# A metaformer layer on one core: normalised tokens go to channel order at once, and ACT's copies sum them for the gate

## Chip, core and metric

One core of one Trainium2 chip runs the whole kernel. The metric is the device time of one execution in microseconds (us), median of the runs. The engines are TensorE (PE, matmuls into PSUM, with its weight loads shown as PEld), VectorE (DVE), ScalarE (ACT), GpSimd (POOL, which here only issues indirect DMAs) and SyncE (SP, which issues the other DMAs). They run beside each other, each through its own queue in order, and wait for each other by semaphores.

## What is computed

For each of 32 images of 256 channels by 4096 tokens (64 x 64 places), all in float32:

```python
# conv branch
n = _ln_c(x)                                   # over the channels of a token
pooled = n.mean(axis=(2, 3))                   # a number a channel and image
h = relu(pooled @ w1.T + b1)
delta = 2 * sigmoid(einsum('koh,bh->bko', w2, h) + b2) - 1
# a, b: [1, 0] plus delta's even part, [1, 0] plus half its odd part, k = 0, 1
y = max over k of (n * a_k + b_k)
x = x + y
# feed-forward for the chosen half of the tokens
t = tokens of x;  z = _ln_t(t)
weights = z @ wr + br
idx = the 2047 tokens of highest weight
ffn = (gelu(z[idx] @ w1 + b1) @ w2 + b2) * weights[idx]
t = t + z + (ffn at idx)
```

## The kernel before

An image has 32 blocks of 128 tokens. T, of which there are three in SBUF, holds an image by token (partition = token of a block, 256 channels and 4 extra columns). X holds four chunks of 512 tokens by channel (partition = channel of a half, two halves), straight from x. An image passes through these stages, eight chunks of 512 tokens each where nothing else is said:

- LT loads the tokens into T. N1 takes the statistics of each token (bn_stats, L826), N1M turns them into a scale and an offset, NORM applies these in place on ACT (L661), four blocks a chunk.
- The mean over all tokens, for the gate: NORM on PE (L515) multiplies T by a column of ones, 16 matmuls of 512 columns in four column groups, into one PSUM bank; SUM copies it to SBUF on DVE (L844) and adds the partial rows with four small matmuls (L526); SE1 to SE4 are the gate's two small layers, ending in coef.
- CV on PE transposes a chunk of T to channel order, eight transposes of 128 x 128 into two PSUM banks (L475, the helper flip_block). CV on ACT reads the bank and writes the second branch (L678), CV on DVE reads the bank and takes the maximum with the first (L876) and adds it to X (L882). LX loads X.
- N2 transposes X back to tokens (PE L475, ACT L652 copies into T), computes the router's columns (L565, copied by ACT at L655, flattened at L503) and takes the second statistics (L833). N2M and TK select 2047 tokens in eight rounds of counting (L913, L918, PE L574, L795), RANK1 and RANK2 give each its place.
- ZS applies the second norm to all tokens, half the chunks on DVE (L851), half on ACT (L710). DO writes them out. SC scatters the chosen rows to a table in DRAM, one indirect DMA for each of the 32 blocks (L442).
- RL loads 512 chosen rows, four times; XN and XT normalise and transpose them (L688, L475) and split them into high and low parts (L695, L972). The FFN proper is 32 steps an image: six products of 128x512 of the first layer (L610), gelu on ACT (L723) and a cast to the high part (L729), the low part on DVE (L982), and, three steps later, six products of the second layer (L622). YT brings the result back to tokens (L703, L475, L965), and FS scatters it into the output (L454).

What runs when is written out by hand. The table AT gives for each stage and engine a step for each chunk, in steps of the FFN (0 to 31 is the image's own FFN, negative is before it; halves are the second half of a step). A period is 32 steps: the FFN of image b, with the later stages of b - 1 and the earlier ones of b + 1, b + 2 and b + 3 folded in at their step modulo 32; at one place they stand in the order of the table. Before image 0's FFN there are three periods without FFN work, behind image 31's one more for its end. Three periods are one turn of the loop of the device. On PE a step is: six products of the first layer, the jobs of the first half step, six products of the second layer, the jobs of the second half. On ACT: gelu, jobs, cast, jobs. PE's first layer in step s needs the gelu of step s - 2; gelu of step s needs the low part of step s - 2.

XT, YT, N2, CV, TK, RANK1 and NORM share three PSUM banks in a ring (aux_ps), in PE's order; PE waits in bank_of until the bank's last reader is done, for CV that is DVE's maximum (s_max).

The lines that the change touches: AT (L30 to L73), PE's jobs NORM, SUM, SE1 and CV (L508 to L549), bank_of (L477), ACT's CV (L671), DVE's set-up (L750 to L761), SUM, SE1 and CV (L842 to L883).

## Time and profile before

| | us |
|---|---|
| median of 3 runs | 4171.35 (4168.57 to 4171.62) |
| the profiled execution, whole | 4167.44 |
| its span, first to last instruction | 4165.6 |
| PE busy | 4012.1 (96%) |
| DVE busy | 3404.3 (82%) |
| ACT busy | 3201.2 (77%) |
| POOL busy | 1572.9 (38%) |

The profile is one execution. Busy is the union of an engine's instructions, so overlapping ones count once; the busy time of a group is the union within the group, and groups of one engine can overlap each other. L12 is line 12 of the kernel; a transposition always shows L475, and its tiles tell which job it is (psum<-ident,T is CV, psum<-ident,X is N2, psum<-ident,un is XT or YT). The start of an instruction is sharp, the end of a matmul is modelled. A wait is shown as "waiter <- awaited". PEclk is the share of the full TensorE clock, 2.4 GHz, that was granted.

### The profile page before, as it was taken

What the parts mean: (1) busy time and instruction counts of PE and PEld (TensorE: products, weight loads), DVE (VectorE), ACT (ScalarE), POOL (GpSimd) and SP (SyncE); (2) the same over time, 40 slices, a digit from 0 to 9 for tenths busy, and PEclk for the clock granted to TensorE, in tenths of its full rate; (3) what the DMA queues carried; (4) which work ended last, traced back from release to release, by engine and by line L of the source; (5) the groups of instructions that cost most, each with busy time, mean ns of one, the idle gap of its engine ahead of it and who ended that gap; (6) DMA issues with size and microseconds to landing.
All of it is one profiled execution on the core that took longest, in us unless ns stands there. A gap on an engine that the chain in (4) does not pass through costs nothing.

```text
span 4165.6 us, 85204 instructions
## 1 busy us (share of the span) xinstructions
PE 4012.1 (96%) x24900; PEld 3209.9 (77%) x24900; DVE 3404.3 (82%) x9230; ACT 3201.2 (77%) x5954; POOL 1572.9 (38%) x1541
## 2 busy tenths in 40 slices
PE   4499999999999999999999999999999999999998
PEld 2377778877778877778877788877778877777877
DVE  6788888888888888888888888888888888888753
ACT  3578878778878777878778878778878777878765
POOL 0333344433334443334443334443334443334441
PEclk8699999999999999999999999999999999999999
DMA  5445444445444445444445444445444445444330
GB/s 166 138 151 172 147 157 149 157 139 174 150 150 149 157 140 173 152 148 150 157 143 171 151 147 152 155 141 173 156 142 152 154 148 167 160 138 135 105 107 31
DMA packets 436235, 614.89 MB, mean 148 GB/s; under 512 B 42688, under 2 KB 314754, under 8 KB 435740
## 3 DMA queue, kind: packets, MB, share of 16 engines
q1 hardware_dynamic: 362012, 473.43, 35.7%
q0 software_dynamic: 73728, 135.56, 9.2%
q8 instruction: 226, 3.70, 0.4%
q14 instruction: 269, 2.20, 0.2%
HBM read 339.15 MB, written 337.64 MB: 162 GB/s over the span
## 4 chain that ended last, share of the span: by engine, by line
PE 86%; ACT 6%; DVE 4%; issue 3%; POOL 1%; SPq 0%; DMA 0%; POOLq 0%; DVEq 0%; ACTq 0%
PE psum L610 31%; PE psum L622 31%; PE psum L475 15%; ACT T L661 4%; PE psum L565 3%; PE psum L515 3%; POOL x_table L442 1%; ACT g L723 1%; PE psum L503 1%; PE psum L526 1%; DVE stats L826 1%; ACT g_hi L729 0%; DVE g_lo L982 0%; DVE above L913 0%; DVE T L851 0%
## 5 line engine op out<-in xcount | busy, mean ns | idle before, releaser
L454 POOL DMA_INDIRECT out<-rows x512 | 532.1, 1039 | 2029.3 <-DVE rows L965 1891.6
L442 POOL DMA_INDIRECT x_table<-T,index x1024 | 1039.6, 1015 | 560.1 <-issue 557.1
L723 ACT ACTIVATE g<-psum,fb 128x512 f32<-128x512 f32 x1024 | 704.3, 688 | 318.0 <-PE psum L610 206.3
L982 DVE TENSOR_TENSOR g_lo<-g,g_hi 128x512 fp32r<-128x512 f32 x1024 | 697.3, 684 | 255.8 <-ACT g_hi L729 206.3
L610 PE MATMUL psum<-xs_hi,w_hi 128*128 128x512 f32 x2048 | 850.9, 415 | 14.7 <-DVE xs_lo L972 5.7
L622 PE MATMUL psum<-g_hi,w_hi 128*128 128x512 f32 x2048 | 849.7, 415 | 1.3 <-ACT un L703 1.3
L610 PE MATMUL psum<-xs_lo,w_hi 128*128 128x512 f32 x2048 | 803.2, 392 | 0.0
L610 PE MATMUL psum<-xs_hi,w_lo 128*128 128x512 f32 x2048 | 801.2, 391 | 0.0
L622 PE MATMUL psum<-g_hi,w_lo 128*128 128x512 f32 x2048 | 801.1, 391 | 0.0
L622 PE MATMUL psum<-g_lo,w_hi 128*128 128x512 f32 x2048 | 799.8, 391 | 0.0
L729 ACT CAST g_hi<-g 128x512 fp32r<-128x512 f32 x1024 | 635.4, 620 | 14.9
L678 ACT ACTIVATE branch<-psum,coef 128x512 f32<-128x512 f32 x512 | 371.3, 775 | 227.3 <-PE psum L475 176.5
L661 ACT ACTIVATE T<-T,offset,rstd 128x256 f32<-128x256 f32 x1024 | 527.1, 594 | 0.0
L622 PEld LDWEIGHTS psum<-g_hi,w_hi 128*128 128x128 f32 x2048 | 385.2, 188 | 122.4 <-issue 54.9
L833 DVE BATCH_NORM_STATS2 stats<-T 128x6 f32<-128x256 f32 x1024 | 358.4, 412 | 145.4 <-ACT T L652 145.3
L610 PEld LDWEIGHTS psum<-xs_hi,w_hi 128*128 128x128 f32 x2048 | 387.3, 189 | 112.0 <-issue 24.5
L610 PEld LDWEIGHTS psum<-xs_lo,w_hi 128*128 128x128 f32 x2048 | 385.1, 188 | 84.9
L622 PEld LDWEIGHTS psum<-g_hi,w_lo 128*128 128x128 f32 x2048 | 384.4, 188 | 84.5
L610 PEld LDWEIGHTS psum<-xs_hi,w_lo 128*128 128x128 f32 x2048 | 387.0, 189 | 62.2
L622 PEld LDWEIGHTS psum<-g_lo,w_hi 128*128 128x128 f32 x2048 | 386.2, 189 | 62.0
L876 DVE SCALAR_TENSOR_TENSOR branch<-psum,coef,branch 128x512 f32<-128x512 f32 x512 | 361.9, 747 | 87.8 <-ACT branch L678 87.4
L882 DVE SCALAR_TENSOR_TENSOR X<-branch,coef,X 128x512 f32<-128x512 f32 x512 | 359.6, 743 | 0.0
(119 smaller groups left out, 5447.5 us busy)
## 6 DMA issues: line engine op xcount, KB each, us to landing
T<-x_tokens SPq DMA_DIRECT2D x256, 512.0 KB, 6.1
X<-x SPq DMA_DIRECT2D x256, 512.0 KB, 4.6
out<-T SPq DMA_DIRECT2D x256, 512.0 KB, 4.7
rows<-x_table SPq DMA_DIRECT2D x128, 520.0 KB, 3.9
x_table<-T,index POOLq DMA_INDIRECT x1024
out<-rows POOLq DMA_INDIRECT x512, 2.4
T<-ffn_w SPq DMA_DIRECT2D x2, 1024.0 KB, 6.5
cw<-conv_w SPq DMA_DIRECT2D x2, 128.0 KB, 4.2
```

What stands on the lines that cost most here:

```text
L442: pool.indirect_dma_start(x_table[q], IndirectOffsetOnAxis(ap=index[:, j:j + 1], axis=0), T[q][:, j, :], None, bounds_check=CHOSEN - 1, oo ...
L454: pool.indirect_dma_start(out, IndirectOffsetOnAxis(ap=row_id, axis=0), rows[k][:, i, 0:C], None, bounds_check=ROWS - 1, oob_is_err=False) ...
L475: return nc.tensor.matmul(out, src, ident[:], is_transpose=True, skip_group_check=True, **flags)
L610: m = nc.tensor.matmul(bank[:], w[:, half, h * P:(h + 1) * P], v[f % 2][:, half, :], start=(n == 0), stop=(n == 5))
L622: m = nc.tensor.matmul(y_ps[half][:], w[:, h, half * P:(half + 1) * P], v[:], start=(h == 0 and n == 0), stop=(h == HB - 1 and n == 2))
L661: a = nc.scalar.activation(row, row, ACT.Identity, bias=offset1[:, j:j + 1], scale=rstd[0][:, j:j + 1])
L678: nc.scalar.activation(branch[h][:], p.bank(job, h)[:], ACT.Identity, bias=coef[:, h, 3:4], scale=coef[:, h, 2:3]).then_inc(s_branch, 1)
L723: nc.scalar.activation(fresh[:], h_ps[s % 2][:], ACT.Gelu_apprx_tanh, bias=fb1[:, h:h + 1]).then_inc(s_g, 1)
L729: nc.scalar.copy(g_hi[s % HI_RING][:], fresh[:]).then_inc(s_ghi, 1)
L876: nc.vector.scalar_tensor_tensor(branch[h][:], p.bank(job, h)[:], coef[:, h, 0:1], branch[h][:], ALU.mult, ALU.max).then_inc(s_max, 1)
L882: nc.vector.scalar_tensor_tensor(at, branch[h][:], coef[:, h, 1:2], at, ALU.add, ALU.add).then_inc(s_x2, 1)
L982: nc.vector.tensor_tensor(g_lo[place(q, s, LO_RING)][:], g[place(q, s, G_RING)][:], g_hi[s % HI_RING][:].bitcast(F32), ALU.subtract).then_ ...
```

## The change

After NORM of a chunk, a new job XC follows: PE transposes the chunk to channel order (the eight transposes that CV had), and ACT copies both banks back over the same four blocks of T, two blocks for each half of the channels. Each copy gives the sum of its 512 numbers too (accum_out, into parts, 2 x 8 numbers a channel). PE's jobs NORM and SUM go, with DVE's SUM; pooled becomes a reduction of parts on DVE. CV has no PE job any more, and its ACT and DVE jobs read T in SBUF, not PSUM. A bank of XC is free when ACT has copied it. DVE's set-up of three small constants moves behind the moments of image 0. And AT has new steps for nearly all jobs.

```diff
-    ("RL", "SP"): (-3, 3, 11, 19),
-    ("XN", "ACT"): (-4, 4.5, 12.5, 20),
-    ("FS", "POOL"): (13.5, 23.5, 28.5, 28.5),
-    ("LX", "SP"): (-59, -56.5, -54, -51.5, -49, -46.5, -44, -41.5),
-    ("CV", "PE"): (-55, -51.5, -48.5, -48, -47, -41.5, -40, -38.5),
-    ("CV", "ACT"): (-54.5, -52, -48.5, -48.5, -47.5, -42, -40.5, -39),
-    ("CV", "DVE"): (-53, -51, -48, -48, -46, -41.5, -39.5, -38),
-    ("N2", "PE"): (-52.5, -50, -47.5, -45, -42.5, -39, -37, -35),
-    ("N2", "ACT"): (-52.5, -50, -48.5, -45, -42.5, -39.5, -37, -35.5),
-    ("N2", "DVE"): (-52, -49.5, -47, -45, -42.5, -37.5, -36, -35),
-    ("DO", "SP"): (-23.5, -22, -20.5, -19, -17.5, -16, -14.5, -13),
-    ("SC", "POOL"): (-18.5, -18.5, -18.5, -18.5, -18.5, -18.5, -12.5, -12.5),
-    ("LT", "SP"): (-92.5, -90.5, -88.5, -86.5, -84.5, -82.5, -80.5, -78.5),
-    ("N1", "DVE"): (-88.5, -87, -82, -82, -77.5, -77.5, -77.5, -76),
-    ("N1M", "DVE"): (-73, -71),
-    ("NORM", "ACT"): (-70.5, -69.5, -67, -65.5, -65.5, -63.5, -59.5, -59),
-    ("NORM", "PE"): (-58,),
-    ("SUM", "DVE"): (-58,),
-    ("SUM", "PE"): (-57.5,),
-    ("SE1", "DVE"): (-57.5,),
-    ("SE1", "PE"): (-57,),
-    ("SE1", "ACT"): (-56.5,),
+    ("RL", "SP"): (-8.5, -2.5, 5.5, 13.5),
+    ("XN", "ACT"): (-3.5, 4, 12.5, 19.5),
+    ("FS", "POOL"): (14.5, 24, 28.5, 31),
+    ("LX", "SP"): (-62.5, -60, -57.5, -55, -52.5, -50, -47.5, -45),
+    ("CV", "ACT"): (-54.5, -53.5, -48.5, -48.5, -46, -41.5, -39.5, -36.5),
+    ("CV", "DVE"): (-53, -52.5, -48, -48, -44.5, -39.5, -39.5, -36),
+    ("N2", "PE"): (-53, -51, -47, -45, -43, -38.5, -36.5, -35),
+    ("N2", "ACT"): (-53, -50, -47.5, -45.5, -42.5, -39, -36.5, -35.5),
+    ("N2", "DVE"): (-51.5, -49.5, -46.5, -44.5, -42.5, -38, -36, -35),
+    ("DO", "SP"): (-19, -17.5, -16, -14.5, -13, -11.5, -10, -8.5),
+    ("SC", "POOL"): (-17, -17, -17, -17, -17, -16.5, -9, -9),
+    ("LT", "SP"): (-93.5, -91.5, -89.5, -87.5, -85.5, -83.5, -81.5, -79.5),
+    ("N1", "DVE"): (-90.5, -88, -84.5, -83, -78.5, -78, -77.5, -76),
+    ("N1M", "DVE"): (-75.5, -72),
+    ("NORM", "ACT"): (-72, -71, -68, -67, -66, -64.5, -61, -60),
+    ("SE1", "DVE"): (-58,),
+    ("SE1", "PE"): (-56.5,),
+    ("SE1", "ACT"): (-57.5,),
+    ("XC", "PE"): (-70, -69.5, -66.5, -65, -64.5, -63, -59, -58),
+    ("XC", "ACT"): (-71, -69, -67, -65.5, -65, -63.5, -59.5, -59),
...
+        def by_channel(q, k, h):
+
+            return T[q][:, 4 * k + 2 * h:4 * k + 2 * h + 2, 0:C]
+
+        def two_blocks(tile):
+            return tile[:].rearrange("p (j c) -> p j c", j=2)
 
...
+                    elif kind == "XC":
+                        pe.wait_ge(s_chan, 2 * CHUNKS * b + 2 * k + i + 1)
...
-                if kind == "NORM":
-
-                    bank = bank_of(p, job, 0)
-                    for n in range(BLOCKS // 2):
-                        if n % 2 == 0:
-                            pe.wait_ge(s_norm, CHUNKS * b + n // 2 + 1)
-                        i = n % 4
-                        m = nc.tensor.matmul(bank[32 * i:32 * (i + 1), :], ones_c[:],
-                                             T[q][:, 2 * n:2 * n + 2, 0:C], start=(n < 4),
-                                             stop=(n >= BLOCKS // 2 - 4), tile_position=(0, 32 * i),
-                                             skip_group_check=True)
-                    m.then_inc(s_part, 1)
-                elif kind == "SUM":
-                    pe.wait_ge(s_sums, b + 1)
+                if kind == "XC":
+                    pe.wait_ge(s_norm, CHUNKS * b + k + 1)
+                    for h in range(HALVES):
+                        bank = bank_of(p, job, h)
+                        for i in range(4):
+                            t = flip_block(bank[:, tokens(i, P)], T[q][:, 4 * k + i, h * P:(h + 1) * P],
+                                           start=(i == 0), stop=True)
+                        t.then_inc(s_xc, 1)
+                elif kind == "SE1":
+                    pe.wait_ge(s_pooled, b + 1)
                     if later(b, 1):
                         pe.wait_ge(s_keys, b)
-                    for h in range(HALVES):
-                        for n in range(2):
-                            m = nc.tensor.matmul(gate_ps[:, POOL_COL + h:POOL_COL + h + 1],
-                                                 sums[:, n, h * P:(h + 1) * P], ones_f[:, 0:1],
-                                                 start=(n == 0), stop=(n == 1))
-                    m.then_inc(s_pool, 1)
-                elif kind == "SE1":
-                    pe.wait_ge(s_pooled, b + 1)
                     for h in range(HALVES):
                         m = nc.tensor.matmul(gate_ps[:, SE_COL:SE_COL + 1], cw1[:, h, :], pooled[:, h:h + 1],
                                              start=(h == 0), stop=(h == HALVES - 1))
...
-                elif kind == "CV":
-                    for h in range(HALVES):
-                        bank = bank_of(p, job, h)
-                        for i in range(4):
-                            t = flip_block(bank[:, tokens(i, P)], T[q][:, 4 * k + i, h * P:(h + 1) * P],
-                                           start=(i == 0), stop=True)
-                        t.then_inc(s_cv, 1)
...
+                elif kind == "XC":
+                    if k == 0 and later(b, 1):
+                        act.wait_ge(s_pooled, b)
+                    act.wait_ge(s_xc, 2 * CHUNKS * b + 2 * k + 2)
+                    for h in range(HALVES):
+                        nc.scalar.activation(by_channel(q, k, h), two_blocks(p.bank(job, h)), ACT.Identity,
+                                             accum_out=parts[:, h, k:k + 1]).then_inc(s_chan, 1)
...
-                    for h in range(HALVES):
-                        act.wait_ge(s_cv, 2 * CHUNKS * b + 2 * k + h + 1)
+                    act.wait_ge(s_chan, 2 * CHUNKS * b + 2 * k + 2)
+                    for h in range(HALVES):
                         if k:
                             act.wait_ge(s_x2, 2 * CHUNKS * b + 2 * k + h - 1)
-                        nc.scalar.activation(branch[h][:], p.bank(job, h)[:], ACT.Identity,
+                        nc.scalar.activation(two_blocks(branch[h]), by_channel(q, k, h), ACT.Identity,
                                              bias=coef[:, h, 3:4], scale=coef[:, h, 2:3]).then_inc(s_branch, 1)
                 elif kind == "XN":
...
-            nc.vector.memset(ones_f[:], 1.0)
             nc.vector.memset(ones_sq, 1.0)
-            nc.vector.memset(ones_c[:, 1:32], 0.0)
-            nc.vector.memset(ones_c[:, 0:1], 1.0)
             nc.vector.memset(ones_row[:], 1.0)
             nc.vector.memset(ones_b[:], 1.0).then_inc(s_zero, 1)
-            dve.wait_ge(s_const, DMA * 15)
-            nc.vector.memset(rw_c[:, :, 1:32], 0.0)
-            nc.vector.tensor_copy(rw_c[:, :, 0], rw[:])
-            nc.vector.tensor_copy(tri[:], tri_f).then_inc(s_wsplit, 1)
-            dve.wait_ge(s_rws, 1)
-            link(nc.vector.tensor_scalar(rw_sum[:], aux_ps[0][:, 0:1], -1.0, None, ALU.mult))
+            def prepare():
+                dve.wait_ge(s_const, DMA * 15)
+                nc.vector.memset(rw_c[:, :, 1:32], 0.0)
+                nc.vector.tensor_copy(rw_c[:, :, 0], rw[:])
+                nc.vector.tensor_copy(tri[:], tri_f).then_inc(s_wsplit, 1)
+                dve.wait_ge(s_rws, 1)
+                link(nc.vector.tensor_scalar(rw_sum[:], h_ps[0][:, 0:1], -1.0, None, ALU.mult))
 
             def split_weights():
                 dve.wait_ge(s_wload, 2 * DMA)
...
-                elif kind == "SUM":
-                    dve.wait_ge(s_part, b + 1)
-                    nc.vector.tensor_copy(sums[:].rearrange("p n c -> p (n c)"),
-                                          p.bank(("NORM", off, 0))[:]).then_inc(s_sums, 1)
...
-                    dve.wait_ge(s_pool, b + 1)
-                    nc.vector.tensor_copy(pooled[:], gate_ps[:, POOL_COL:POOL_COL + HALVES]).then_inc(s_pooled, 1)
+                    dve.wait_ge(s_chan, 2 * CHUNKS * (b + 1))
+                    nc.vector.tensor_reduce(pooled[:], parts[:], AX_X, ALU.add).then_inc(s_pooled, 1)
...
-                        nc.vector.scalar_tensor_tensor(branch[h][:], p.bank(job, h)[:], coef[:, h, 0:1],
-                                                       branch[h][:], ALU.mult, ALU.max).then_inc(s_max, 1)
+                        nc.vector.scalar_tensor_tensor(two_blocks(branch[h]), by_channel(q, k, h), coef[:, h, 0:1],
+                                                       two_blocks(branch[h]), ALU.mult, ALU.max).then_inc(s_max, 1)
...
                         if job == ("N1M", AHEAD, 1) and p.offsets == (AHEAD,):
+                            prepare()
                             split_weights()
```

## Rows read from the trace of the kernel before

**Rows 1.** The page: busy time of each engine, and PE's clock in 40 slices.

```profile
PE 4012.1 (96%) x24900; PEld 3209.9 (77%) x24900; DVE 3404.3 (82%) x9230; ACT 3201.2 (77%) x5954; POOL 1572.9 (38%) x1541
...
PEclk8699999999999999999999999999999999999999
```

**Rows 2.** From:to length, busy PE PEld DVE ACT POOL, PEclk, DMA share, GB/s.

```profile
355.60:3851.00 3495.40, 3481.02 (x21816) 2790.31 (x21817) 2972.59 (x8078) 2794.73 (x5217) 1378.07 (x1347) 1.00 0.47 153
...
1979.00:2353.30 374.30, 372.66 (x2335) 298.80 (x2334) 318.19 (x865) 298.98 (x559) 147.11 (x145) 1.00 0.47 153
```

**Rows 3.** Waits of that turn: waiter <- awaited, us in total, times, longest.

```profile
PEld psum L515 <- ACT T L661: 1.3, 5, 0.4
```

**Rows 4.** Groups of that turn: form, count, busy us, mean ns, idle before.

```profile
L723 ACT ACTIVATE g<-psum,fb 128x512 f32<-128x512 f32 x97 | 66.7, 688 | 26.7 <-PE psum L610 16.2 <-DVE g_lo L982 10.2
...
L729 ACT CAST g_hi<-g 128x512 fp32r<-128x512 f32 x96 | 59.6, 621 | 1.3
...
L661 ACT ACTIVATE T<-T,offset,rstd 128x256 f32<-128x256 f32 x96 | 49.6, 595 | 0.0
...
L678 ACT ACTIVATE branch<-psum,coef 128x512 f32<-128x512 f32 x48 | 34.8, 775 | 20.4 <-PE psum L475 17.3 <-DVE X L882 3.1
L876 DVE SCALAR_TENSOR_TENSOR branch<-psum,coef,branch 128x512 f32<-128x512 f32 x48 | 33.9, 747 | 7.5 <-ACT branch L678 7.5
L882 DVE SCALAR_TENSOR_TENSOR X<-branch,coef,X 128x512 f32<-128x512 f32 x48 | 33.7, 743 | 0.0
...
L652 ACT COPY T<-psum 128x512 f32<-128x512 f32 x48 | 25.9, 590 | 2.7 <-PE psum L475 2.7
...
L695 ACT CAST xs_hi<-psum 128x512 fp32r<-128x512 f32 x24 | 12.9, 593 | 10.6 <-PE psum L475 10.6
...
L844 DVE COPY sums<-psum 128x512 f32<-128x512 f32 x3 | 2.1, 692 | 2.0 <-PE psum L515 2.0
L795 DVE DVE_READ_ACCUMULATOR junk<-psum 128x1 f32 x24 | 2.0, 82 | 0.0
...
L666 ACT ACTIVATE hid<-psum,cb 128x1 f32<-128x1 f32 x3 | 0.8, 256 | 0.0
```

**Rows 5.** PE in order of time: start us, length, line, operation.

```profile
1978.97 3.65 PE L515 MATMUL psum<-T,ones_c 128*32 128x512 f32 x32
1982.55 0.50 PE L622 MATMUL psum<-g_hi,w_hi 128*128 128x512 f32 x1
1982.88 0.39 PE L622 MATMUL psum<-g_lo,w_hi 128*128 128x512 f32 x1
1983.11 0.39 PE L622 MATMUL psum<-g_hi,w_lo 128*128 128x512 f32 x1
...
1984.03 1.04 PE L475 MATMUL psum<-ident,un 128*128 128x128 f32 x8
1984.90 0.95 PE L526 MATMUL psum<-ones_f,sums 128*128 128x1 f32 x8
1985.71 0.48 PE L610 MATMUL psum<-xs_hi,w_hi 128*128 128x512 f32 x1
```

**Rows 6.** Busy time before the FFN (columns of rows 2); PE's first product.

```profile
110.00:140.00 30.00, 12.26 (x72) 6.36 (x64) 25.42 (x97) 14.49 (x31) 0.00 (x0) 0.56 0.47 148
...
214.39 0.80 PE L610 MATMUL psum<-xs_hi,w_hi 128*128 128x512 f32 x1 [4.54 <-DVE xs_lo L972]
```

**Rows 7.** The chain that ended last, at the start: start us, length.

```profile
20.37 10.56 DVE stats L826 x32
...
36.04 15.85 ACT T L661 x32
...
55.29 0.17 DVE pooled L856
```

**Rows 8.** SP's issues before 21 us, first and last that matter.

```profile
0.75 7.18 SPq L355 DMA_DIRECT2D T<-x_tokens  x8
...
20.28 0.25 SPq L375 DMA_DIRECT2D x_table<-spare_row  x1
```

More of the change, by code:

```diff
@@ L30 @@
 AT = {
[30 rows of a table removed]
-    ("NORM", "ACT"): (-70.5, -69.5, -67, -65.5, -65.5, -63.5, -59.5, -59),
-    ("NORM", "PE"): (-58,),
-    ("SUM", "DVE"): (-58,),
-    ("SUM", "PE"): (-57.5,),
-    ("SE1", "DVE"): (-57.5,),
-    ("SE1", "PE"): (-57,),
-    ("SE1", "ACT"): (-56.5,),
-    ("SE2", "DVE"): (-57,),
-    ("SE2", "PE"): (-56,),
-    ("SE3", "DVE"): (-56.5,),
-    ("SE3", "ACT"): (-56.5,),
-    ("SE4", "DVE"): (-55.5,),
[29 rows of a table added]
+    ("NORM", "ACT"): (-72, -71, -68, -67, -66, -64.5, -61, -60),
+    ("SE1", "DVE"): (-58,),
+    ("SE1", "PE"): (-56.5,),
+    ("SE1", "ACT"): (-57.5,),
+    ("SE2", "DVE"): (-56.5,),
+    ("SE2", "PE"): (-55.5,),
+    ("SE3", "DVE"): (-56,),
+    ("SE3", "ACT"): (-55.5,),
+    ("SE4", "DVE"): (-54.5,),
+    ("XC", "PE"): (-70, -69.5, -66.5, -65, -64.5, -63, -59, -58),
+    ("XC", "ACT"): (-71, -69, -67, -65.5, -65, -63.5, -59.5, -59),
 }
@@ L91, in bank_uses @@
         for job in plan_["PE"][slot]:
-            if job[1] in offsets and job[0] in ("XT", "YT", "N2", "CV"):
+            if job[1] in offsets and job[0] in ("XT", "YT", "XC", "N2"):
                 uses += [job + (h,) for h in range(2)]
-            elif job[1] in offsets and job[0] in ("TK", "RANK1", "NORM"):
+            elif job[1] in offsets and job[0] in ("TK", "RANK1"):
                 uses.append(job + (0,))
@@ L175, in metaformer_kernel @@
         z_offset = sb("z_offset", [P, BLOCKS], F32)
-        ones_c = sb("ones_c", [P, 32], F32)
-        sums = sb("sums", [P, 2, C], F32)
+        parts = sb("parts", [P, HALVES, CHUNKS], F32)
         pooled = sb("pooled", [P, HALVES], F32)
@@ L224, in metaformer_kernel @@
         s_norm = sem("s_norm")
[L225 to L227 removed]
+        s_xc = sem("s_xc")
+        s_chan = sem("s_chan")
         s_pooled = sem("s_pooled")
@@ L469, in _ @@
             for h in range(HALVES):
-                rws = nc.tensor.matmul(aux_ps[0][:, 0:1], ones_sq, rw[:, h:h + 1],
+                rws = nc.tensor.matmul(h_ps[0][:, 0:1], ones_sq, rw[:, h:h + 1],
                                        start=(h == 0), stop=(h == HALVES - 1))
@@ L484, in bank_of @@
                         pe.wait_ge(s_copied, 2 * CHUNKS * b + 2 * k + i + 1)
-                    elif kind == "CV":
-                        pe.wait_ge(s_max, 2 * CHUNKS * b + 2 * k + i + 1)
-                    elif kind == "NORM":
-                        pe.wait_ge(s_sums, b + 1)
+                    elif kind == "XC":
+                        pe.wait_ge(s_chan, 2 * CHUNKS * b + 2 * k + i + 1)
                     elif kind == "TK":
@@ L542, in stage @@
                     m.then_inc(s_se, 1)
-                elif kind == "CV":
-                    for h in range(HALVES):
-                        bank = bank_of(p, job, h)
-                        for i in range(4):
-                            t = flip_block(bank[:, tokens(i, P)], T[q][:, 4 * k + i, h * P:(h + 1) * P],
-                                           start=(i == 0), stop=True)
-                        t.then_inc(s_cv, 1)
                 elif kind == "N2":
```

8 lines of the change are left out of this document (1 added, 7 removed), and 28 rows, old and new, of the table AT.

## The prediction

> **What bounds the kernel now.** I read the page first: TensorE (PE) is busy 96% of the span, VectorE (DVE) 82%, ScalarE (ACT) 77%, and the granted clock is at the upper of its two levels, 2.4 GHz, in every slice behind the first two [rows 1]. A busy PE is not yet a bound, because matmul ends are modelled. So the second view is the stretches: from 355.6 to 3851.0 us PE idles only 14.4 us of 3495.4, and in one turn of the loop (three images, 374.3 us, 124.8 each) it is busy 372.7 us, DVE 318.2, ACT 299.0 [rows 2]. Third, the waits of that turn: one of the few that PE itself shows is NORM's for ACT, 1.3 us in five times [rows 3], while the groups show ACT waiting for PE's products 16.2 us, for its transposes 17.3 and 10.6, and for DVE's g_lo 10.2 [rows 4]. Fourth, the order in time: PE's products follow each other every 0.23 us, and whatever stands between them (transposes, sums, router columns) delays the next by its own length [rows 5]. So from 214 us, where the first image's FFN starts [rows 6], PE's queue sets the time: what leaves it comes off, provided ACT and DVE then keep the faster pace. The first 214 us are a ladder through DVE, ACT and POOL for image 0.
>
> **What leaves PE.** The 16 column-sum matmuls of NORM start at 1978.97 and the next product at 1982.55: 3.58 us. The four matmuls of SUM start at 1984.90 and the next product at 1985.71: 0.81 us [rows 5]. Behind an interruption the first product takes 0.33 us to the next one and not 0.23, so NORM, alone between two groups of products, costs 0.10 more; SUM shared its interruption with transposes that stay. That is 4.5 us an image. I take distances between starts, as the lengths overlap their neighbours (3.65 and 0.95 would say 4.7). The 64 transposes of CV are not removed: they are the same instructions as XC, 0.87 us for eight of the kind [rows 5], at other steps. SUM of images 2 to 31, thirty of them, runs beside FFN work; those of images 0 and 1 fall into the ladder. So 30 x 4.5 = 135 us is what PE offers.
>
> **What ACT gets.** Sixteen new copies of 128x512 from PSUM to SBUF an image. The row is N2's copy, 25.9 us for 48, so 0.54 us each, 8.7 us an image [rows 4]. Each also hands out its sum. No ACT row shows that. The bounds are nothing (the sum has no time of its own) and the smallest instruction with a column operand that ACT shows, 0.256 us; the only read of an accumulator in the trace is DVE's, 0.082 us [rows 4]. I take 0.15 us, between the last two, as ACT's short rows are longer than DVE's: 2.4 us an image, 0 to 4.1. CV's 16 branch activations read SBUF, not PSUM. The casts show the difference: 620 ns from SBUF (g_hi), 593 from PSUM (xs_hi) [rows 4], 0.03 us each, 0.4 an image. Below zero I exclude, for no row has SBUF faster on ACT. Sum 11.5 us: ACT goes from 99.7 to 111.2 us an image, 92% of the 120.3 us (124.8 less 4.5) that PE would need. It has 9 us free where it had 25.
>
> The two casts in [rows 4] have the longer one reading SBUF, 27 ns apart. The Trainium skill (ScalarE: Activation LUTs, "Step-by-step: what each stage is for") says that ScalarE sits closer to PSUM than to SBUF, a rule against this change: conv now reads farther away and the new copies write SBUF. It states the placement for the destination; taken at the casts' 27 ns it is the 0.4 us an image already in the sum, and taken at nothing the sum would be 0.4 us less.
>
> **What DVE gets.** It loses the copy of the sums, 0.69 us, and its copy of pooled becomes a reduction of 16 numbers, about 0.2. Its branch operation reads SBUF where it read PSUM: 747 ns before, and the X operation beside it, wholly SBUF, 743 [rows 4], so nothing. DVE stays at about 105.5 us, 88% of 120.3.
>
> **What is queued behind the new waits.** On PE XC waits for NORM of its chunk, and the FFN's products stand behind it. Its steps lie 1.5 to 2 after NORM's on ACT; before, NORM on PE waited for the last NORM of ACT at one step's distance and that cost those 1.3 us in three images [rows 3], so I put this at about nothing. Its PSUM banks come free by one ACT copy and no longer by ACT and then DVE; CV on ACT and DVE waits for nothing of PE. That frees what ACT waited there (17.3 us in three images, [rows 4]), but ACT, not being the bound, gains only room.
>
> What is late next is ACT's lump of work. From step 24 over the period's end to step 37 the new table gives ACT 8 NORM, 8 XC, 3 N2, 2 CV, 2 YT, 2 XN, 2 XT beside 14 gelu and cast pairs. By the busy times of [rows 4] (2.07 a NORM, and an XN of the same form, 1.38 an XC, 1.35 an N2 with its small copy, 1.5 a CV, 1.3 a YT, 1.07 an XT, 1.31 a pair) that is 61.8 us. Groups overlap a little: the twelve ACT groups of the turn, from g's 66.7 down to hid's 0.8 and one smaller, add to 323 where ACT is busy 299, a factor 0.925, so 57.2. PE in these steps has 14 x 12 products at 0.23 less a trifle (38.1) and 7 XC, 3 N2 (eight transposes and as much again of router columns), 2 YT, XT and small things (13.4): 51.5. ACT falls 5.7 us behind (7.3 with the dear read); with the old table the same steps give 47.4 against 47.5. PE may lead by about two steps, some 7 us, before it waits for gelu, so most is swallowed. DVE has a lump at steps 11 to 20: 6 N1, 5 CV, 4 N2, 2 YT and the ranks beside ten g_lo, some 42.5 us, and now the first N1M too, 2.6 more. PE's work there shrinks from 39.4 to 36.2, as four CV left it. So DVE falls 9 us behind instead of 3, and gelu waits for g_lo of two steps before, some 7 us: here 1 to 2 us an image may come out. I put 1.2 us of new PE waiting on each image, between nothing and 4.
>
> **The head.** Statistics no longer wait for the constants: before, they start at 20.37 [rows 7], while the tokens' DMAs are issued by 7.9 us [rows 8]; with DVE's 10.56 us they could end near 16 instead of 30.9. But ACT waits for rows that SP issues until 20.5 [rows 8] and that take 2 or 3 us, and loads a table, so NORM begins near 24 instead of 36.04 [rows 7]: 12 us. Then 16 copies (some 11 us, and 2 of waiting) interleave with NORM's 15.85, and the column sums between its end at 51.9 and pooled at 55.3 [rows 7] go: pooled near 53.5. CV of images 0 and 1 loses its transposes, image 1 its column sums at a clock of 0.56 [rows 6], which may give another 6; DVE, busy 25.4 of 30 us there [rows 6], gives little more. POOL's 32 scatters follow the index as before. Sum: 8 us off, between 15 off and 5 on. The three lines that set up DVE's constants now stand behind image 0's moments, hidden beside NORM; the weights' split likewise.
>
> **What is moved on the queues.** SP: RL of the first rows (23.5 in the period, was 29) is ahead of the last DO and the next image's LX. It waits for all scatters of the image (SC at steps 15 to 23), so the last DO and the next LX may leave some steps later, while X is first wanted at step 11 of the next period and POOL's FS asks for DO at 14.5: over ten steps cover it, and if they were gone, each late step would cost PE one step, 3.7 us. POOL's order (FS0, eight SC, three FS) does not change. LT comes a step earlier, N1 up to two. The tail has neither NORM nor XC; I take 0, give or take 3.
>
> **Sum.** Against the profiled execution's own 4167.44 us (span 4165.6): 30 x (4.5 - 1.2) = 99, head 8: 4060. The median of the runs stands 3.9 higher: 4064.
>
> **The rivals.** (a) PE stays full: ACT's lag is wholly swallowed. For it: a PE that idles 1.6 us in three images with ACT at 80% [rows 2]. Against: 92%. 30 x 4.5 + 8 = 143: 4028. Chance 0.30. (b) ACT sets the pace: a read of 0.256 us brings it to 113 us, and of the 8 to 10 us that it now waits on partners each image a good part stays: 122 to 123 us an image, a gain near 2, 60 in all, and nothing at the head: about 4110. Chance 0.17. (c) Slower: XC stands ahead of the products and waits for NORM, because PE leads ACT by the very two steps that separate them. The point is 4.5 / 8 = 0.56 us for each XC job; at 1 us, half a NORM job, PE loses 8 and gains 4.5 an image: 30 x 3.5 = 105 on top, 4276, and at 0.7 us 4205. For it: ACT's lump lies just in those steps. Against: the 1.3 us of [rows 3]. Chance 0.08. (d) The new lump takes back just what PE gave (4.5 us an image): no change, 0.05.
>
> The Trainium skill (ScalarE: Activation LUTs, "What ACT_TABLE_LOAD costs") gives an activation with immediate scale and bias 186 ns and 0.833 ns an element, and says that neighbours overlap by 93; as an estimate from that page a copy of 512 adds 520 ns, 0.3 us an image less than the row's.
>
> **How the numbers follow.** My forecast, 4064 (4045 to 4085), has 0.40. The range takes in (a) with its head and (b), and leaves (c), (d) and the far end of the head out: 4018 to 4130. A change under 0.2%, 8 us, can't be told from none. Faster: 0.40 + 0.30 + 0.17 and a little of (d), 0.88; within: 0.04; slower 0.08.
>
> **What would show it.** PE: no L515 and L526, products still 0.23 us apart, a period near 121.5. ACT: busy near 111 us an image and a row for the read of the accumulator with its length. The waits: "PE products for ACT g" grown from nearly nothing to about 3 us a turn; for (c) transposes of T waiting for NORM. Head: NORM's start near 24, first product near 206. I am wrong if ACT's read is over 0.3 us, if PE's idle time passes 4 us an image, or if the head slips behind 214.

## The result and the profile after

The changed kernel takes 4099.28 us (median of 4 runs, 4094.91 to 4104.24) beside 4171.28 for the kernel before: ratio 0.983, 95% interval 0.9818 to 0.9842. That is 72 us faster, inside the range, and 35 us short of the forecast. The profiled execution took 4094.91, its span is 4092.8.

The page of the changed kernel, against [rows 1]: busy time by engine, the chain that ended last by engine, and the groups of the changed reads.

```profile
PE 3880.7 (95%) x23620; PEld 3172.4 (78%) x23620; DVE 3391.2 (83%) x9195; ACT 3476.9 (85%) x6978; POOL 1600.1 (39%) x1541
...
PE 71%; ACT 13%; DVE 7%; issue 6%; POOL 1%; DMA 1%; SPq 0%; DVEq 0%; ACTq 0%; POOLq 0%
...
L857 DVE SCALAR_TENSOR_TENSOR branch<-T,coef,branch 128x512 f32<-128x512 f32 x512 | 368.8, 750 | 127.1 <-ACT branch L665 127.0
...
L665 ACT ACTIVATE branch<-T,coef 128x512 f32<-128x512 f32 x512 | 391.0, 816 | 55.8 <-DVE X L863 54.6
```

PE lost 131.4 us of busy time, ACT gained 275.7. In the chain that ended last, where PE had 86% and "issue" 3%, PE has 71% and "issue" 6%: that is time in which an engine waited for nothing that the profile shows.

The first view that says where the gain went short is the length of the periods, taken between successive starts of the gate's hid (L666 before, L653 after), one an image:

| | before | after |
|---|---|---|
| plain period (21) | 124.0 to 124.3 | 119.3 to 119.9 |
| every third, with the loop's jump back (8) | 126.0 to 126.1 | 128.7 to 129.7 |
| first, images 1 to 2 | 106.7 | 109.0 |
| hid of image 1, from the start | 136.41 | 134.76 |
| behind hid of image 31, to the end | 307.0 | 302.1 |

So 21 x -4.45 = -93.5, 8 x +3.15 = +25.2, the first period +2.3, together -66.0 between images 1 and 31; with -1.65 ahead and -4.9 behind that is the span's -72.8 but for rounding. A plain period gained all that PE had given. Had the eight others gained as much, the kernel would be 8 x (4.45 + 3.15) = 61 us faster.

PE's timeline of the changed kernel at such a turn; a "..." stands where products follow at the usual distance:

```profile
1918.17 1.03 PE L476 MATMUL psum<-ident,T 128*128 128x128 f32 x8
1922.68 0.79 PE L590 MATMUL psum<-xs_hi,w_hi 128*128 128x512 f32 x1 [3.47 <-issue]
1923.27 0.63 PE L590 MATMUL psum<-xs_hi,w_lo 128*128 128x512 f32 x1
...
1924.97 0.63 PE L590 MATMUL psum<-xs_lo,w_hi 128*128 128x512 f32 x1
1928.50 0.49 PE L602 MATMUL psum<-g_hi,w_hi 128*128 128x512 f32 x1 [2.90 <-issue]
```

And the same place in the kernel before, with the two jobs on which PE had last waited (YT's transposes and a row of the router):

```profile
1952.99 1.03 PE L475 MATMUL psum<-ident,un 128*128 128x128 f32 x8
1953.86 0.28 PE L503 MATMUL psum<-pick,lines 128*128 128x4 f32 x2
...
1956.61 0.39 PE L622 MATMUL psum<-g_hi,w_lo 128*128 128x512 f32 x1
1957.30 0.49 PE L610 MATMUL psum<-xs_hi,w_hi 128*128 128x512 f32 x1 [0.31 <-issue]
```

From the last job on which PE waits to the first product behind the jump it is 4.51 us after and 4.31 or 3.44 before, nearly alike. But before, twelve products lay in between and left 0.31 us bare; after, XC of chunk 4 is itself the last job ahead of the jump, and 3.47 us lie bare. A second gap of 2.90 us follows six products later, and between the gaps products start 0.43 us apart, not 0.23.

The stretches of the changed kernel (columns of [rows 2]): a turn up to past the jump, in which PE idles 4.7 us of 365.0, then the first gap, and the second; under them the same place of the kernel before.

```profile
1560.00:1925.00 365.00, 360.27 (x2214) 294.79 (x2213) 314.91 (x858) 323.06 (x652) 149.23 (x144) 0.99 0.47 155
1917.68:1922.68 5.00, 1.53 (x12) 1.13 (x11) 2.35 (x12) 5.00 (x14) 0.00 (x0) 0.97 0.72 233
1924.00:1928.50 4.50, 1.60 (x5) 0.70 (x4) 3.15 (x7) 1.30 (x2) 0.00 (x0) 0.80 1.02 339
```

```profile
1952.30:1957.30 5.00, 4.69 (x26) 3.68 (x25) 4.48 (x16) 4.18 (x9) 1.32 (x2) 1.00 0.17 58
```

In the second gap the DMA engines are fully busy (share 1.02, 339 GB/s), where the stretch ahead of the jump had 0.17 before. The timeline of SP's queue shows whose transfers these are. After:

```profile
1918.90 0.34 SPq L417 DMA_DIRECT2D rows<-x_table  x1
1919.59 1.75 SPq L403 DMA_DIRECT2D X<-x  x1
1921.59 1.20 SPq L356 DMA_DIRECT2D T<-x_tokens  x2
...
1923.88 0.37 SPq L356 DMA_DIRECT2D T<-x_tokens  x1
```

Before:

```profile
1943.48 0.60 SPq L355 DMA_DIRECT2D T<-x_tokens  x1
1966.08 0.40 SPq L407 DMA_DIRECT2D out<-T  x1
```

Before, SP's batch of loads was issued by 1944.1, 13 us ahead of the first product behind the jump; the moved steps of RL, DO and LX set another across it. The waits of PE over the whole execution (waiter <- awaited, us, times, longest), of the changed kernel: eight and six waits for "issue", 44.0 us.

```profile
PE psum L590 <- issue: 24.7, 8, 3.5
...
PE psum L602 <- issue: 19.3, 6, 3.8
```

Of the kernel before, where they are eight short ones:

```profile
PE psum L610 <- issue: 4.4, 8, 1.1
```

The profile has the jump itself too, under PEldq, PE's sequencer (shortest, median and longest of nine, in ns). Of the changed kernel, then of the one before:

```profile
L311 PEldq COMPARE_BRANCH  x9: 82/3466/3906, 813.1 to 3762.2; - x9
```

```profile
L317 PEldq COMPARE_BRANCH  x9: 83/3633/4228, 830.5 to 3825.4; - x9
```

Eight of the nine jump back, in 3.3 to 4.2 us; the last goes on, in 0.08. At the turn above the jump starts at 1918.42, while PE runs the last transposes; before, at 1953.54, with the twelve products still to run. So the jump is as long before as after, and what differs is how much work PE still has meanwhile. The trace shows what moves during it: a DMA packet of 16 KB of the kind "instruction", from 1919.44 to 1920.96 after, 1954.56 to 1955.72 before. In all sixteen jumps back of the two kernels there is one, the jump ends 1.2 to 1.5 us behind it, and the first product starts 0.35 to 0.40 us behind the jump. The next such packet starts 0.3 to 1.0 us behind the first product in the kernel before, but 2.8 to 4.1 in the changed one (1925.95 to 1926.94 here), and the second gap ends 1.5 to 1.9 us behind its end. From the first product to that packet (1922.7 to 1925.9) the DMA engines are busy to 0.95. Both gaps thus go with a transfer of code.

Two causes offered themselves, each of this one place: (A) loads in flight across the jump, (B) PE's last wait standing right ahead of it. That it was the jump at all was a third question.

### The profile page after: what moved, and what is told of

It reads as the page before. It is cut to its first block, busy times and chain, and to the rows that moved or that the text cites. A ratio compares the mean times of both kernels' runs of the same rounds, so it can differ in the third digit from the quotient of the medians.

```text
span 4092.8 us, 83796 instructions
## 1 busy us (share of the span) xinstructions
PE 3880.7 (95%) x23620; PEld 3172.4 (78%) x23620; DVE 3391.2 (83%) x9195; ACT 3476.9 (85%) x6978; POOL 1600.1 (39%) x1541
## 4 chain that ended last, share of the span: by engine, by line
PE 71%; ACT 13%; DVE 7%; issue 6%; POOL 1%; DMA 1%; SPq 0%; DVEq 0%; ACTq 0%; POOLq 0%
PE psum L602 28%; PE psum L590 28%; PE psum L476 12%; ACT T L641 4%; PE psum L545 2%; ACT branch L665 2%; ACT g L710 2%; ACT g_hi L716 1%; ACT T L649 1%; POOL x_table L443 1%; DVE g_lo L963 1%; DVE X L863 1%; DVE stats L818 1%; ACT T L632 1%; DVE stats L811 1%
## 5 line engine op out<-in xcount | busy, mean ns | idle before, releaser
L443 POOL DMA_INDIRECT x_table<-T,index x1024 | 1082.4, 1057 | 550.6 <-issue 547.7
L455 POOL DMA_INDIRECT out<-rows x512 | 516.5, 1009 | 1938.7 <-DVE rows L946 1625.2
L710 ACT ACTIVATE g<-psum,fb 128x512 f32<-128x512 f32 x1024 | 715.0, 698 | 226.7 <-DVE g_lo L963 127.8
L602 PE MATMUL psum<-g_hi,w_hi 128*128 128x512 f32 x2048 | 849.0, 415 | 25.5 <-issue 19.3
L716 ACT CAST g_hi<-g 128x512 fp32r<-128x512 f32 x1024 | 644.2, 629 | 14.3
L641 ACT ACTIVATE T<-T,offset,rstd 128x256 f32<-128x256 f32 x1024 | 538.1, 628 | 5.5 <-DVE offset L825 5.5
L857 DVE SCALAR_TENSOR_TENSOR branch<-T,coef,branch 128x512 f32<-128x512 f32 x512 | 368.8, 750 | 127.1 <-ACT branch L665 127.0
L665 ACT ACTIVATE branch<-T,coef 128x512 f32<-128x512 f32 x512 | 391.0, 816 | 55.8 <-DVE X L863 54.6
L649 ACT ACTIVATE T<-psum 128x512 f32<-128x512 f32 x512 | 306.9, 621 | 107.5 <-PE psum L476 106.5
```

What stands on the lines that cost most here:

```text
L443: pool.indirect_dma_start(x_table[q], IndirectOffsetOnAxis(ap=index[:, j:j + 1], axis=0), T[q][:, j, :], None, bounds_check=CHOSEN - 1, oo ...
L455: pool.indirect_dma_start(out, IndirectOffsetOnAxis(ap=row_id, axis=0), rows[k][:, i, 0:C], None, bounds_check=ROWS - 1, oob_is_err=False) ...
L602: m = nc.tensor.matmul(y_ps[half][:], w[:, h, half * P:(half + 1) * P], v[:], start=(h == 0 and n == 0), stop=(h == HB - 1 and n == 2))
L641: a = nc.scalar.activation(row, row, ACT.Identity, bias=offset1[:, j:j + 1], scale=rstd[0][:, j:j + 1])
L665: nc.scalar.activation(two_blocks(branch[h]), by_channel(q, k, h), ACT.Identity, bias=coef[:, h, 3:4], scale=coef[:, h, 2:3]).then_inc(s_b ...
L710: nc.scalar.activation(fresh[:], h_ps[s % 2][:], ACT.Gelu_apprx_tanh, bias=fb1[:, h:h + 1]).then_inc(s_g, 1)
```

## The experiments

Ratios are to the kernel before, run beside each; "plain" and "turn" are period lengths as above, read from each one's trace.

| label | median us | ratio (95%) | plain | turn |
|---|---|---|---|---|
| e1_after_old_sp | 4065.47 | 0.9748 (0.9732 to 0.9765) | 119.7 | 124.5 to 127.1 |
| e2_before_new_loads | 4187.62 | 1.0043 (1.0028 to 1.0057) | 124.1 | 127.4 to 130.0 |
| e3_after_loop9 | 4039.14 | 0.9687 (0.9671 to 0.9703) | 119.6 | two: 131.0, 130.1 |
| e4_before_no_sums | 4111.87 | 0.986 (0.9843 to 0.9876) | 121.5 to 123.2 | 124.4 to 124.7 |
| e5_after_loads_held | 4067.49 | 0.9757 (0.974 to 0.9773) | 119.7 | 124.3 to 127.1 |
| e6_after_xc4_moved | 4076.81 | 0.9778 (0.9762 to 0.9795) | 119.9 | 126.0 to 126.9 |
| e7_after_both | 4041.96 | 0.9694 (0.9677 to 0.971) | 119.9 | 121.8 to 122.0, one 123.6 |
| e8_after_no_sum_out | 4085.67 | 0.9795 (0.9779 to 0.9811) | 119.0 to 119.4 | 128.1 to 131.1 |
| e9_after_xc34_moved | 4163.9 | 0.9991 (0.9981 to 1.0) | 122.2 to 125.5 | 125.7 to 128.4 |
| e10_after_both_loop9 | 4024.84 | 0.9653 (0.9637 to 0.9669) | 119.8 | two: 122.1, 123.2 |
| e11_before_no_sums_free | 4109.38 | 0.9858 (0.9842 to 0.9875) | 121.0 to 123.3 | 124.4 to 124.7 |
| e12_after_setup_in_front | 4107.19 | 0.9854 (0.9837 to 0.987) | 119.7 | 127.9 to 129.5 |

**SP's steps of before in the changed kernel**

```diff
-    ("RL", "SP"): (-8.5, -2.5, 5.5, 13.5),
+    ("RL", "SP"): (-3, 3, 11, 19),
```

and LX, LT and DO likewise. 

> The changed kernel with SP's steps (LX, LT, RL, DO) as they were before. Theory A (loads in flight at the loop's turn hold up the fetch of the next instructions): SP's burst of loads again ends some 7 us before the turn, every third period falls from 129.2 to about 121.6 us, the other two stay at 119.7, so nine turns give back 9 x 7.5 = 67 us: about 4032. Rival B (the longer gap at the turn comes with the changed code itself, more ACT instructions, or ACT being behind at the period's end, whatever the DMAs do): the third period stays near 129, time within 0.3% of 4099.

34 us came back of the 61, and of the 67 expected by theory A. The turn's first gap stays at 3.1 to 3.6 us; the second is mostly gone.

```profile
1905.58 1.03 PE L476 MATMUL psum<-ident,T 128*128 128x128 f32 x8
1910.11 0.49 PE L590 MATMUL psum<-xs_hi,w_hi 128*128 128x512 f32 x1 [3.50 <-issue]
```

So the queue's steps were not free, and they were not all.

**The new steps of RL, LX and LT in the kernel before.** 

> The kernel before with only the steps of LX, LT and RL of the changed one. Theory A: the turn of the loop, 1.9 us dearer than another period so far, becomes some 9 us dearer: 9 x 7.5 = 67 us, about 4238, or less where the scatter ends earlier than in the changed kernel and the burst misses the turn in part. Rival B: no change, 4171 give or take 8.

0.43% slower, the interval clear of 1: the loads alone cost the old kernel 18 us and not 67, in its turns (127.4 to 130.0, was 126.0) and nowhere else (plain 124.1).

**Nine periods in a turn of the loop, in the changed kernel**

```diff
+LOOP = 9
-            with eng.Fori(0, (N_FULL - peeled) // TURN) as i:
-                for k in range(TURN):
+            with eng.Fori(0, (N_FULL - peeled) // LOOP) as i:
+                for k in range(LOOP):
```

> The changed kernel with nine periods in a turn of the loop and not three, so three turns and not nine; loads at the same steps. Theory A, with the fetch slow only where the program jumps back: six of nine dear turns become cheap periods, 6 x 9.4 = 56 us off: about 4043. If straight code starves as well when loads saturate the DMA (the fetch is slow at each period's begin, the turn only being the one that shows), little is gained: 4090 to 4100. Rival B with ACT's lag: no gain either.

Only the number of jumps back changes, from eight to two. 60 us came back, and only two periods are long (131.0, 130.1); every other third one, with the same steps and the same loads, is plain. It is the jump.

**The kernel before without its sums**: PE's NORM and SUM and DVE's SUM left out, and pooled a constant. 

> The kernel before without PE's column sums (NORM and SUM on PE, the copy of the sums on DVE); pooled is filled with a constant column, so the gate doesn't see the image. All steps as before. It measures the term of the prediction by itself: 30 x 4.5 = 135 us off by the distances between starts, some 5 more in the head: about 4031, if PE is the bound in every period. If ACT and DVE bound part of the time, less: 4050 to 4100.

58 us faster, where 30 x 4.5 = 135 lay in PE's queue; the 4031 expected was missed by 81 us. PE then waits elsewhere:

```profile
PE psum L512 <- DVE pooled L832: 89.2, 32, 32.0
```

**Loads held back behind the first DO, in the changed kernel**

```diff
-    ("DO", "SP"): (-19, -17.5, -16, -14.5, -13, -11.5, -10, -8.5),
+    ("DO", "SP"): (-31, -17.5, -16, -14.5, -13, -11.5, -10, -8.5),
```

> The changed kernel with DO of chunk 0 at step -31, ahead of LX and LT in SP's order: it waits for DVE's ZS of chunk 0, the first work behind the loop's turn, so SP's burst of loads can't start before the turn is over. All else as changed. Theory A (loads in flight slow the fetch): the turn's PE gap shrinks from 4.3 us to the 2.2 of the kernel before, the second gap goes, the clock stays up: the dear period falls from 129.2 to about 123.5, 8 x 5.7 = 46 us: 4053. Theory C (what counts is that PE's queue is empty at the jump, as XC of chunk 4 waits for ACT right ahead of it): the loads matter little and the gap of some 3 us stays: 4075 to 4085.

31.8 us of gain over the changed kernel. SP's burst now comes at 1915.97 to 1926, behind the jump, and the stretch of the first gap has an idle DMA (share 0.03). Yet that gap is there:

```profile
1906.33:1911.33 5.00, 1.84 (x13) 1.38 (x12) 2.57 (x14) 5.00 (x14) 0.00 (x0) 1.00 0.03 8
```

```profile
1907.13 1.04 PE L476 MATMUL psum<-ident,T 128*128 128x128 f32 x8
1911.33 0.49 PE L590 MATMUL psum<-xs_hi,w_hi 128*128 128x512 f32 x1 [3.16 <-issue]
1914.66 0.79 PE L602 MATMUL psum<-g_hi,w_hi 128*128 128x512 f32 x1 [1.49 <-DVE g_lo L963]
```

I had held that the loads lengthen the first gap too. Here that fell: 4.20 us from the transposes to the product with nothing moving, 4.51 with the loads, and the jump's median is 3.473 us for 3.466. What they cost at this place is the second gap, which is 1.49 us now, and on g_lo, no longer on "issue". The second packet of code is back at 0.3 to 1.0 us behind the first product in all eight turns, as in the kernel before.

**XC of chunk 4 one step later, in the changed kernel**

```diff
-    ("XC", "PE"): (-70, -69.5, -66.5, -65, -64.5, -63, -59, -58),
-    ("XC", "ACT"): (-71, -69, -67, -65.5, -65, -63.5, -59.5, -59),
+    ("XC", "PE"): (-70, -69.5, -66.5, -65, -63.5, -63, -59, -58),
+    ("XC", "ACT"): (-71, -69, -67, -65.5, -64, -63.5, -59.5, -59),
```

> The changed kernel with XC of chunk 4 moved on PE and ACT by one step, from the last job ahead of the loop's turn to the first behind it. Loads as changed. Theory C: PE's sequencer reaches the jump with XC of chunk 3 and six products still to run, some 2.2 us of work and not 0.8, so the turn costs 1.5 to 3 us less: 8 x 2 = 16 off, 4083, or less. Theory A alone: nothing, 4099 give or take 8, as the fetch still runs beside the loads and takes longer than that work.

22.5 us of gain, again in the turns alone. XC of chunk 3 is now the last wait. The loads still cross the jump, and from that job to the product it takes 6.21 us, where the changed kernel had 4.51:

```profile
1908.23 1.03 PE L476 MATMUL psum<-ident,T 128*128 128x128 f32 x8
1914.44 0.79 PE L590 MATMUL psum<-xs_hi,w_hi 128*128 128x512 f32 x1 [3.79 <-issue]
```

The first gap is no shorter (3.79 us), but what follows it is: 0.20 us of "issue" at this turn, at most 2.4 at another, 9.4 in all, where the second gaps of the changed kernel had 2.7 to 3.8 us each. The jump itself is longer:

```profile
L311 PEldq COMPARE_BRANCH  x9: 83/4955/5929, 809.6 to 3741.1; - x9
```

Its packet of code starts 2.2 to 3.5 us into it, where it was 0.9 to 1.0. From the jump's start to that packet (1908.2 to 1911.6) the DMA engines move 299 GB/s. So, against what I had expected, the gain isn't the cover alone, and here the loads do lengthen the jump: they come at another moment of it.

**Both edits.** 

> Both edits together. If the fetch takes 2.2 us without loads and PE has 2.2 us queued, the turn costs next to nothing beyond a plain period: 8 x 8.5 = 68 us off, 4031, more than the two single gains together if they cover each other. If only one of the causes is real, the time is that of its own run.

57.3 us of gain, against 31.8 + 22.5 = 54.3: the causes add. A turn costs 2.0 us, but for the first (3.7), as it did before the change (1.9). Of the 54.2 us between the two profiled spans, 17.6 are busy time of PE with the same 23620 instructions (3880.7 and 3863.1), at a mean granted clock of 0.977 and 0.982: the products behind the gaps no longer run at the lower one.

```profile
1896.11 1.04 PE L476 MATMUL psum<-ident,T 128*128 128x128 f32 x8
...
1898.13 0.39 PE L602 MATMUL psum<-g_hi,w_lo 128*128 128x512 f32 x1
1900.33 0.49 PE L590 MATMUL psum<-xs_hi,w_hi 128*128 128x512 f32 x1 [1.81 <-ACT g L710]
```

4.22 us again from the last wait to the product; the transposes and six products fill it up to 1898.52, and 1.81 lie bare. The profile names ACT's gelu as releaser of them. But that gelu ends at 1899.61 and the jump at 1899.97, and the product starts 0.36 us behind the jump, the distance that the kernels before and after have with no gelu named: the jump came last.

**The copies without their sum**: accum_out left out, parts zero. 

> The changed kernel without accum_out in the 16 copies of an image (parts is zero, so the gate doesn't see the image). ACT loses 117 us of reads in all. If ACT's load costs PE nothing in a plain period, these stay at 119.7; at the turn ACT reaches XC's copies earlier, so PE's queue may be released some tenths of a us earlier: at most 8 x 1 us, and 3 to 4 us in the head: 4088 to 4096. If ACT were the bound, 30 x 3 = 90 us off.

13.6 us faster, 0.4 us a plain period; the turns are no shorter (129.9 in the mean, was 129.2). ACT's busy time is 3435.6 and not 3476.9: 41.3 / 512 = 0.08 us for each sum.

**XC of chunks 3, 4 and 5 later, with the loads held.** 

> As the run with both edits, but XC of chunk 3 too is moved behind the loop's turn, so PE passes its last wait on ACT more than a whole step (3.7 us) ahead of the jump. The traces so far have 4.0 to 4.4 us from the start of the last waiting job to the first product behind the jump, with the DMA idle. Theory C: with some 4 us of products queued behind that wait the turn's rest of 2 us goes: 8 x 2 = 16 off the 4042 of both edits, 4026. If the rest is ACT's gelu being late (the profile names it there), it stays at 4042, or grows as ACT's copies bunch up behind the turn: 4042 to 4055.

A miss: 122 us slower than with chunk 4 alone.

```profile
PE psum L476 <- DVE count L899: 83.8, 31, 3.7
```

XC (the line is the transposes' of T) fell on a bank of the ring of three that TK's counting still read, and PE waited for DVE with the FFN behind it. XC thus holds up the products as in rival (c), but by the bank and not by NORM. Of the 119.5 us between the spans of this run and e7_after_both PE idles 84, and the other 35 are busy time (3898.2 for 3863.1) of the same instructions, at a mean granted clock of 0.971 for 0.982. As the three jobs moved at once, it says nothing on a fuller cover at the jump.

**Both edits and nine periods a turn.** 

> Both edits (loads held, XC of chunk 4 moved) and nine periods to a turn. Six more turns of 2 us each go: 4042 - 12 = 4030, and this should be the fastest of the versions. If the gains were not the turn's, they would add to the 60 us that nine periods gave alone: 3982.

4024.84, the fastest kernel here, 3.5% below the one before: six jumps fewer at 2.0 us give 12 of the 17 us beneath e7_after_both, and its plain periods are some 0.1 us shorter.

**As e4_before_no_sums, with pooled (a constant) waiting for nothing.** 

> The kernel before without the column sums, once more, but pooled, again a constant, waits for nothing, and CV's transposes wait for NORM of their chunk. The earlier run of this kind lost 1.8 us a period in PE's wait for pooled. If that wait was all that kept it from the forecast, the periods fall from 124.1 to 119.7, the turn keeps its 1.9: 30 x 4.4 = 132 off, and 3 in the head: 4035. If the old places of the jobs can't run faster on ACT or DVE, the periods stay near 121.5: 4090.

```profile
PE psum L512 <- DVE pooled L833: 80.6, 32, 21.7
```

4109.38, neither of the two times expected. The wait stays though DVE waits for no partner: PE reaches SE1 before DVE has come to pooled in its own order. In the old table NORM's 3.6 us of PE time had covered that. So taking the sums out of the old table is worth 59 us, 1.8 us in a plain period (122.3 in the mean for 124.16). The other 2.6 of the 4.45 came with the rest of the change, of which these runs part neither the new places nor conv's reads from SBUF.

**DVE's set-up in front again, in the changed kernel.** 

> The changed kernel with DVE's set-up back in front of image 0's statistics. By the forecast the move gave 12 us at NORM's start, of which the head kept less. NORM starts at 26.5 us in the changed kernel and 36 in the one before, so it should start near 37 here and all behind it 10 us later: 4109. If the head is held later by something else (DVE's work of images 0 and 1, POOL), the loss is smaller, 0 to 5: 4099 to 4104.

7.9 us slower. NORM starts at 35.81, about where it did before, and hid of image 0 comes 9.1 us later (66.84 for 57.78).

## Why the prediction was right or wrong

**What PE gives: right.** 4.5 us an image forecast, 4.45 measured in the plain periods, and products still 0.23 us apart.

**New waiting from ACT's and DVE's lumps: wrong.** I took 1.2 us an image off; rival (a), that all is swallowed, is what the plain periods show: 119.7, where 124.15 less my 3.3 is 120.9. (The 121.5 that I named is the mean over three periods with the dear one in it; that came to 122.9.) The waits of 1560 to 1925 us in the changed kernel:

```profile
ACT g L710 <- DVE g_lo L963: 12.7, 12, 2.8
...
PE psum L602 <- DVE g_lo L963: 2.9, 1, 2.9
ACT g L710 <- PE psum L590: 2.7, 9, 0.5
```

ACT waits for PE's products 2.7 us, where it was 16.2 [rows 4]: it has lost its slack to PE as I expected, but PE's products wait for it and for DVE nowhere but behind the jump, where the 2.9 us stand. The some 3 us of "PE products for ACT g" that I had named as a sign are not there. e8_after_no_sum_out bounds what ACT's load still costs: with 41 us less on ACT a period is 0.4 us shorter.

**What ACT gets: the size was off.** 11.5 us an image forecast, 275.7 / 32 = 8.6 measured. The groups of that stretch:

```profile
L649 ACT ACTIVATE T<-psum 128x512 f32<-128x512 f32 x48 | 28.9, 625 | 10.9 <-PE psum L476 10.8
L632 ACT COPY T<-psum 128x512 f32<-128x512 f32 x48 | 25.8, 598 | 0.0
L682 ACT CAST xs_hi<-psum 128x512 fp32r<-128x512 f32 x24 | 13.2, 616 | 0.2
L649 ACT ACTIVATION_READ_ACCUMULATOR T<-psum 128x1 f32 x48 | 11.2, 233 | 0.0
```

The sum has a row, and near the upper of my bounds (233 ns against 0.256 us), but it overlaps its neighbours and nets 0.08 us, the figure of DVE's read in [rows 4], where I had taken 0.15: 1.3 us an image instead of 2.4. Without it the sixteen copies and conv's reads came to (275.7 - 41.3) / 32 = 7.3 us instead of 9.1, since copies overlap other work on ACT that a group's own union doesn't show. conv from SBUF costs ACT 816 ns against 775 from PSUM, 0.04 us each against my 0.03, and DVE 750 against 747, as good as nothing. Not all of the 41 ns is the read: NORM, whose instruction did not change, rose from 594 to 628 in the mean. Its shortest stayed, though (580 and 583), where conv's shortest went from 764 to 796, so some 30 ns go with the new read, whether by its place or by its two blocks for one run. The Trainium skill's rule (ScalarE: Activation LUTs, "Step-by-step: what each stage is for"), that ScalarE sits closer to PSUM, points the same way; it is worth 0.5 to 0.7 us of ACT an image here.

**What is queued behind the new waits: right in a plain period, missed at the turn.** In a plain period XC costs PE no wait, as taken. But a job with a wait right ahead of the jump lays it bare: 22.5 us for the eight with the loads in flight (e6_after_xc4_moved), 4067.49 - 4041.96 = 25.5 with the loads held (e7_after_both).

**What is moved on the queues: the step that failed.** I costed SP's new steps at nothing by their cover, over ten steps of the FFN until anyone wants the data. That cover is real: from 300 to 3800 us no engine waits for X or rows. (POOL's FS now waits for DO, 177.3 us in seven times, but no wait of PE, ACT or DVE is put down to POOL.) The cost lay in what else used the DMA engines at the new time: the code behind the jump, whose second packet came 2.8 to 4.1 us behind the first product instead of 0.3 to 1.0. The Trainium skill (Runtime: NRT & Kernel Launch, "Instruction fetch mechanics") says that engines fetch code by DMA, ahead of time only in sequence, and that a taken branch beyond what is held stalls until its target is fetched. The trace agrees: a packet of code in each jump back, 3.3 to 4.2 us for the jump against 0.08 where it isn't taken, and plain periods where the jump is gone (e3_after_loop9). With the loads held and no wait at the jump a turn costs 2.0 us (e7_after_both); the burst across it costs 31.8 us of the 61 by e5_after_loads_held. I had neither noted the loop's period of 126.0 beside 124.1 in the kernel before nor asked what stood at its jump; the other half of the cost, XC's wait right ahead of it, has no term in my sum either. Together: 8 x (9.5 - 1.9) = 61 us, which turns rival (a)'s way into 72 instead of some 133.

**The head: wrong size.** -8 forecast, -1.65 measured at hid of image 1. NORM does start early (26.53, was 36.04; 24 forecast), but the first product comes at 217.19, not near 206 and behind 214.39 [rows 6], which I had named as a sign of being wrong. The chain of the changed kernel at its start, without its steps under 0.1 us:

```profile
20.22 4.96 DMA x_table<-spare_row
25.24 1.28 ACT L641
26.53 2.08 ACT T L641 x4
28.66 1.97 PE psum L476 x8
30.63 1.98 PE psum L476 x8
32.64 1.26 ACT T L649 x4
33.91 1.96 ACT T L641 x4
35.91 1.99 PE psum L476 x8
37.92 1.27 ACT T L649 x4
```

NORM of a chunk (1.96), transposes (1.99) and copies (1.27) stand one behind the other, a round of 5.3 us that the chain has three times (from 33.91, 39.19 and 44.47) before a last one of 7.1 with two chunks' transposes. I had priced the transposes at no more than 2 us of waiting in all; at the head they last 1.98 us for eight, where 0.87 is their price in the middle [rows 5]. Eight at 96.34 take the same 1.97 at a granted clock of 0.50, but for 28.6 to 55.6 the profile shows 1.00; which it is isn't settled. The set-up's move is worth 7.9 us by e12_after_setup_in_front (9.3 at NORM's start, where I had 12), and XC's ladder takes it back: pooled starts at 56.91, was 55.29 [rows 7], 53.5 forecast. The tail gave 4.9 us where I had 0 give or take 3, for a reason that no run looked for.

**The rivals.** Rival (b)'s time, about 4110, is nearer to the 4099 measured than my 4064, by luck: ACT does not set the pace. (b) and (c) have nothing in a plain period, though (c)'s mechanism cost 84 us of waiting once XC met a busy bank (e9_after_xc34_moved). From my 107 of gain to the measured 72.5: +36 for the waiting that didn't come (30 x 1.2), -61 for the jumps, -6.8 for the first period, which lost 2.3 where I had counted 4.5, -6.4 for the head, +4.9 for the tail, and -1.5 for 4.45 in place of 4.5 (72.2 by these rounded terms). So a term too dear and one left out partly cancelled, and the range held in part for that reason.

## What to carry to other kernels

When a hand-written order runs in a device loop, compare the period with the jump against the others first: a step moved to just ahead of it, or a burst of loads moved across it, can cost what it does not elsewhere in the table. Keep products or other work without a wait between PE's last wait and the jump, keep large transfers off it, and unroll more periods a turn if code allows. When you move a job for that, see whose bank it then takes in a shared ring (e9_after_xc34_moved). A transfer with ample slack for its data can still cost, by whom it crowds out.

## What the runs showed that I had not expected

- From the last job on which PE waits to the first product behind the jump it takes 4.2 to 4.5 us (4.51 in the changed kernel, 4.20 with an idle DMA, 4.22 in e7_after_both), and 6.21 in e6_after_xc4_moved. It was 4.31 or 3.44 before. The jump on PE's sequencer fills it: it starts once the last wait is met, takes 3.3 to 4.2 us with the packet of code inside it (4.6 to 5.9 in e6_after_xc4_moved, where the packet comes late), and the product follows at 0.35 us. That the jump is the place is shown (e3_after_loop9), and that code moves in both gaps too; what PE's sequencer does in the 1.2 to 1.6 us behind the packet isn't in the trace.
- Behind gaps of 3 us PE comes back at the lower of its clock levels: products 0.43 us apart from 1923.27 to 1932.3 but for a few, at a granted clock of 0.50 (1923.27 to 1925.60 and 1929.32 to 1932.31), 1.2 GHz for 2.4, in the changed kernel. In e5_after_loads_held the first six stay 0.23 to 0.33 apart behind a gap of 3.16 us, and those behind the second wait are at 0.43. Why the one and not the other isn't settled.
- ACT's sum by accum_out shows as an instruction of 229 ns in the mean, and nets 0.08 us.
- DVE too stood for "issue" 3.52 us at that turn (its `above`, L894, at 1923.88), without cost here, as PE was later.
